# Score and value products of the windowed-attention stacks in smaller TensorE tiles, and four banks for transposed scores in the causal phase

### What is the reference?

```python
def local_attention(q, k, v):                 # 16 heads of 64, windows of 32
    bk2, bv2 = look(bk), look(bv)             # each window sees the one before and itself: 64 keys
    sim = einsum('bhwie,bhwje->bhwij', bq, bk2) * 8.0
    sim = where((it < jb) | (it > jb + 32) | (jb == -1), -max, sim)
    return einsum('bhwij,bhwje->bhwie', softmax(sim, -1), bv2)

for i in range(6):
    x = attn_layer(shift_tokens(x), Wqkv[i], q_scale[i], k_scale[i], Wo[i]) + x
    x = ffn_layer(shift_tokens(x), ln_g[i], ln_b[i], W1[i], b1[i], W2[i], b2[i]) + x
```

### Which lines change?

`qT` loses its zeros: a score matmul takes one head and one window, 64 rows by 32 weight columns by 64 keys, at one of eight positions in the array; there are 64 of them to a tile in place of 32, the even heads' results lie in one PSUM bank and the odd heads' in the other. `aT` loses its zeros as well: a value matmul takes one head, one pair of windows and 64 rows by 64 weight columns by 32 queries, at one of four positions; there are 64 in place of 32, and the wait for `vB` moves ahead of both halves. ScalarE moves `qT` and `aT` in one instruction of 128 partitions each instead of two of 64. The inverse deviations are spread over the partitions by transposes in place of matmuls with the identity. The memsets of `qT` and `aT` go. In the causal phase the score units are 512 columns (40 to a head in place of 24) in three single banks, the ring of transposed scores has four banks in place of three, and a round's fourth transposed unit is issued ahead of the value products instead of behind them.

```diff
--- before.py
+++ after.py
@@ -237,9 +237,9 @@
         self.lnb = sb("lnb", [P, DEPTH])
         self.mask = sb("mask", [P, 2, P], BF16)
         self.carry_w = sb("carry_w", [P, 1])
-        self.qT = sb("qT", [P, HP, 4, 2, WIN])
+        self.qT = sb("qT", [P, HP, P])
         self.kT = sb("kT", [P, 2, HP, WIN + P])
-        self.aT = sb("aT", [P, HP, 2, 2, 2, WIN])
+        self.aT = sb("aT", [P, 2, HP // 2, 2, 2, WIN])
         self.vA = sb("vA", [P, 2, INNER])
         self.n2 = sb("n2", [P, 2 * HEADS, 2])
         self.consts, self.rope_in = g.sem("f_consts"), g.sem("f_rope_in")
@@ -280,8 +280,6 @@
 
     def preset(self, pool):
 
-        self.nc.gpsimd.memset(self.qT[:, :, :, :, :], 0.0)
-        self.nc.gpsimd.memset(self.aT[:, :, :, :, :, :], 0.0)
         self.nc.gpsimd.memset(self.kT[:, 1, :, :], 0.0)
         self.nc.gpsimd.memset(self.vA[:, 1, :], 0.0)
         self.nc.gpsimd.memset(self.n2[:, :, :], 1e-24)
@@ -490,9 +488,8 @@
                     if S4:
                         pe.wait_ge(oT_sb, T - 2)
                     for t in range(2):
-                        mm = nc.tensor.matmul(ps[2][:, CH + t * P:CH + t * P + P],
-                                              xr[:, t:t + 1].to_broadcast([P, P]), g.ident[:, :],
-                                              start=True, stop=True, skip_group_check=True)
+                        mm = nc.tensor.transpose(ps[2][:, CH + t * P:CH + t * P + P],
+                                                 xr[:, t:t + 1].to_broadcast([P, P]), g.ident[:, :])
                     mm.then_inc(xr_mm, 1)
 
                 def key_product():
@@ -545,16 +542,20 @@
                         m = mask[r, 1 if first else 0, :].rearrange("p (a n) -> p a n", a=1)
                         nc.tensor.matmul(out, pick, m.to_broadcast([r.stop - r.start, 4, P]),
                                          start=True, stop=False, skip_group_check=True)
-                    for b in range(2):
-                        for hp in range(4 * b, 4 * b + 4):
-                            for wg in range(2):
-                                for u in range(2):
-                                    w = 2 * wg + u
-                                    mm = nc.tensor.matmul(
-                                        ps[0][64 * u:64 * u + 64, hp * P + wg * 64:hp * P + wg * 64 + 64],
-                                        qT[:, hp, w, :, :].rearrange("p a b -> p (a b)"),
-                                        kT[:, 1 - e, hp, WIN * w:WIN * w + 2 * WIN],
-                                        start=False, stop=(u == 1), skip_group_check=True)
+                    for hq in range(4):
+                        for wg in range(2):
+                            for u in range(2):
+                                for hx in range(2):
+                                    hp, w = 4 * hx + hq, 2 * wg + u
+                                    for h2 in range(2):
+                                        r = slice(64 * h2, 64 * h2 + 64)
+                                        at = 64 * u + 32 * hx
+                                        col0 = h2 * CH + hq * P + wg * 64
+                                        mm = nc.tensor.matmul(
+                                            ps[0][at:at + WIN, col0:col0 + 2 * WIN],
+                                            qT[r, hp, WIN * w:WIN * w + WIN],
+                                            kT[r, 1 - e, hp, WIN * w:WIN * w + 2 * WIN],
+                                            start=False, stop=True, skip_group_check=True)
                     mm.then_inc(s_mm, 1)
 
                 def weight_transposes():
@@ -613,20 +614,21 @@
                     mm.then_inc(v_mm, 1)
 
                 def attend():
+                    pe.wait_ge(vB_dma, 32 * (T - 1))
                     pe.wait_ge(aT_sb, T - 1)
+                    pe.nop(nofuse=True)
                     for u, through in ((1, oA_mm), (0, o_mm)):
                         v = vA if u else vB
-                        if u == 0:
-                            pe.wait_ge(vB_dma, 32 * (T - 1))
                         for hp in range(HP):
                             for h2 in range(2):
                                 h = 2 * hp + h2
-                                out = ps[2][64 * h2:64 * h2 + 64, hp * P:hp * P + P]
-                                mm = nc.tensor.matmul(
-                                    out.rearrange("p (a b i) -> p a b i", a=2, b=2)[:, :, u, :],
-                                    v[:, e, h * DH:h * DH + DH],
-                                    aT[:, hp, u, h2, :, :].rearrange("p a b -> p (a b)"),
-                                    start=True, stop=True, skip_group_check=True)
+                                for wg in range(2):
+                                    r = slice(64 * wg, 64 * wg + 64)
+                                    col0 = wg * CH + hp * 64 + u * WIN
+                                    mm = nc.tensor.matmul(
+                                        ps[2][64 * h2:64 * h2 + 64, col0:col0 + WIN],
+                                        v[r, e, h * DH:h * DH + DH], aT[r, h2, hp % 4, u, hp // 4, :],
+                                        start=True, stop=True, skip_group_check=True)
                         mm.then_inc(through, 1)
 
                 def first_product():
@@ -716,12 +718,8 @@
                 def queries_out():
                     act.wait_ge(qT_mm, T)
                     wait(act, s_mm, T - 1)
-                    for h2 in range(2):
-                        r = slice(64 * h2, 64 * h2 + 64)
-                        last = nc.scalar.activation(
-                            qT[r, :, :, h2, :].rearrange("p a b c -> p (a b) c"),
-                            ps[0][r, :].rearrange("p (a c) -> p a c", c=WIN), ACT.Copy)
-                    last.then_inc(qT_sb, 1)
+                    nc.scalar.activation(qT[:, :, :].rearrange("p a b -> p (a b)"), ps[0][:, :], ACT.Copy
+                                         ).then_inc(qT_sb, 1)
 
                 def query_squares():
                     act.wait_ge(q_rot, T + 1)
@@ -742,12 +740,8 @@
                 def weights_out():
                     act.wait_ge(aT_mm, T - 1)
                     wait(act, o_mm, T - 2)
-                    for wg in range(2):
-                        r = slice(64 * wg, 64 * wg + 64)
-                        last = nc.scalar.activation(
-                            aT[r, :, :, :, wg, :].rearrange("p a b c d -> p (a b c) d"),
-                            ps[2][r, :].rearrange("p (a c) -> p a c", c=WIN), ACT.Copy)
-                    last.then_inc(aT_sb, 1)
+                    nc.scalar.activation(aT[:, :, :, :, :, :].rearrange("p a b c d e -> p (a b c d e)"), ps[2][:, :],
+                                         ACT.Copy).then_inc(aT_sb, 1)
 
                 def centred_squares():
                     act.wait_ge(xc_done, G - 1)
@@ -767,7 +761,8 @@
                 def output_out():
                     act.wait_ge(o_mm, T - 1)
                     wait(act, y_mm, T - 2)
-                    nc.scalar.activation(oT[:, :, :].rearrange("p a b -> p (a b)"), ps[2][:, :], ACT.Copy
+                    nc.scalar.activation(oT[:, :, :].rearrange("p a (b c) -> p a b c", b=2),
+                                         ps[2][:, :].rearrange("p (b a c) -> p a b c", b=2, c=2 * WIN), ACT.Copy
                                          ).then_inc(oT_sb, 1)
 
                 def values_out():
@@ -1383,7 +1378,7 @@
         self.vh = sb("vh", [P, 2, TILES, self.MV])
         self.qs = sb("qs", [P, self.NBUF, SEQ], BF16)
         self.ks = sb("ks", [P, self.NBUF, SEQ], BF16)
-        self.mpart = sb("mpart", [P, 2, 2, TILES])
+        self.mpart = sb("mpart", [P, 2, TILES, 4])
         self.loaded, self.zeroed = g.sem("ca_loaded"), g.sem("ca_zeroed")
 
     def load(self, sp):
@@ -1424,8 +1419,8 @@
     place = {i: (q, s) for q in range(NG) for s, i in enumerate(tiles_of[q])}
     pos = {i: q * CH + s * P for i, (q, s) in place.items()}
 
-    s_units = [(i, hf, min((i + 1) * P, (hf + 1) * 2 * CH) - hf * 2 * CH)
-               for i in range(JT) for hf in range(2) if (i + 1) * P > hf * 2 * CH]
+    s_units = [(i, quarter, min((i + 1) * P, (quarter + 1) * CH) - quarter * CH)
+               for i in range(JT) for quarter in range(4) if (i + 1) * P > quarter * CH]
     NSU = len(s_units)
 
     def valid(j, q):
@@ -1435,7 +1430,7 @@
     NTU = sum(len(r) for r in rounds)
     before_round = [sum(len(r) for r in rounds[:j]) for j in range(JT + 1)]
 
-    weight = [cols // P for i, hf, cols in s_units]
+    weight = [cols // P for i, quarter, cols in s_units]
     PER_HEAD = sum(weight)
     done_by = []
     n_done, w_done = 0, 0
@@ -1590,7 +1585,7 @@
                     if q == rounds[j][0]:
                         wait(act, pv_mm, r - 1)
                     n = valid(j, q) * P
-                    nc.scalar.activation(pt[:, r % 2, q, 0:n], ps[:, 4 + slot_after["unit", r, q] % 3, 0:n], ACT.Exp
```

(59 more changed lines are left out.)

### What does the profiler show before the change?

One profiled execution on the slowest core, in us unless ns is written; L12 is line 12 of the kernel. 1 busy time (PEld: TensorE's weight loads), 2 busy tenths in 40 slices (PEclk: granted clock), 3 DMA queues, 4 the chain that ended last, 5 costly groups with the idle time before them and its releaser, 6 DMA issues. The chain is left out here.

```text
span 4204.3 us, 104437 instructions
## 1 busy us (share of the span) xinstructions
PE 3928.1 (93%) x42696; PEld 2751.0 (65%) x42696; DVE 3272.6 (78%) x4401; ACT 3110.0 (74%) x4045; POOL 2109.2 (50%) x1199
## 2 busy tenths in 40 slices
PE   6899999999999999957888869999999999999997
PEld 4577777777777777742333347777777777777775
DVE  4788888888888888746777558888888888888884
ACT  1688888888888888823666738888888888888884
POOL 1566666666666666510000036666666666666662
PEclk8999999999999999977999989999999999999998
DMA  2211111111111111110010022111111121111110
GB/s 76 67 40 34 60 34 50 45 34 55 40 34 60 34 35 35 33 41 31 26 35 26 20 73 60 34 50 45 34 55 39 35 60 34 50 45 34 36 34 25
DMA packets 96177, 177.75 MB, mean 42 GB/s; under 512 B 19708, under 2 KB 62200, under 8 KB 93944
## 3 DMA queue, kind: packets, MB, share of 16 engines
q1 hardware_dynamic: 93784, 172.53, 13.5%
q10 hardware_dynamic: 2080, 0.79, 0.1%
HBM read 54.38 MB, written 4.26 MB: 14 GB/s over the span
## 5 line engine op out<-in xcount | busy, mean ns | idle before, releaser
L1077 POOL TENSOR_TENSOR f_prob<-f_prob,f_sinv 128x1024 f32<-128x1024 f32 x192 | 365.4, 1903 | 850.9 <-DVE f_sinv L902 850.9
L1088 POOL TENSOR_TENSOR f_kn<-f_rot,f_ny 128x1024 f32<-128x1024 f32 x192 | 564.0, 2938 | 435.9 <-DVE f_ny L945 435.6
L747 ACT ACTIVATE f_aT<-f_ps 64x1024 f32<-64x1024 f32 x384 | 390.9, 1018 | 183.7 <-PE f_ps L569 176.9
L848 DVE TENSOR_TENSOR f_rot<-f_ps,f_tab 128x1024 f32<-128x1024 f32 x384 | 460.6, 1220 | 76.0 <-PE f_ps L510 38.6
L897 DVE TENSOR_REDUCE f_ssum<-f_prob 128x16 f32<-128x1024 f32 x192 | 234.2, 1220 | 347.8 <-ACT f_prob L791 347.8
L1593 ACT ACTIVATE ca_pt<-ca_ps 128x256 f32<-128x256 f32 (+3 forms) x928 | 328.4, 425 | 237.9 <-PE ca_ps L1618 152.4
L1081 POOL TENSOR_TENSOR f_rot<-f_rot 128x1024 f32<-128x1024 f32 x192 | 455.0, 2370 | 36.1 <-DVE f_rot L856 36.1
L856 DVE TENSOR_TENSOR f_rot<-f_ps,f_tab 128x1024 f32<-128x1024 f32 x384 | 465.3, 1212 | 0.0
L1083 POOL TENSOR_TENSOR f_rot<-f_rot 128x1024 f32<-128x1024 f32 x192 | 453.9, 2364 | 0.5 <-DVE f_rot L856 0.4
L721 ACT ACTIVATE f_qT<-f_ps 64x1024 f32<-64x1024 f32 x384 | 390.1, 1016 | 71.7 <-PE f_ps L484 69.5
L1767 DVE TENSOR_REDUCE ca_mpart<-ca_ps 128x1 f32<-128x1024 f32 (+7 forms) x384 | 338.4, 909 | 129.0 <-PE ca_ps L1634 66.3
(11 more groups left out here) (176 smaller groups left out, 8377.9 us busy)
## 6 DMA issues: line engine op xcount, KB each, us to landing
f_vB<-f_vA SPq DMA_DIRECT2D x192, 384.0 KB, 3.6
f_vB<-f_vA SPq DMA_DIRECT2D x192, 128.0 KB, 3.4
f_w_qkv<-in_Wqkv SPq DMA_DIRECT2D x12, 1536.0 KB, 8.5
f_xst<-za SPq DMA_DIRECT2D x192, 64.0 KB, 1.8
f_w_o<-in_Wo SPq DMA_DIRECT2D x12, 512.0 KB, 5.3
f_w<-in_W SPq DMA_DIRECT2D x12, 341.0 KB
f_rope<-in_rope SPq DMA_DIRECT2D x2, 1536.0 KB, 13.1
parts_scratch<-ca_part SPq DMA_DIRECT2D x6, 512.0 KB, 2.6
```

Source lines behind the costliest of these rows:

```text
L747: last = nc.scalar.activation(aT[r, :, :, :, wg, :].rearrange("p a b c d -> p (a b c) d"), ps[2][r, :].rearrange("p (a c) -> p a c", c=WIN ...
L848: nc.vector.tensor_tensor(rot1[:, x, :].rearrange("p (h d) -> p h d", d=DH), src, cos.to_broadcast([P, HEADS, DH]), ALU.mult)
L1077: nc.gpsimd.tensor_tensor(heads(prob[:, e, :]), heads(prob[:, e, :]), each_head(sinv[:, :]), ALU.mult).then_inc(a_done, 1)
L1088: nc.gpsimd.tensor_tensor(heads(kn[:, e, :]), heads(rot1[:, 1, :]), each_head(ny[:, HEADS:2 * HEADS]), ALU.mult).then_inc(k_n, 1)
```

### How fast was the old version?

| | us |
|---|---|
| median of three runs | 4206.59 |
| profiled execution, its own time | 4206.1 |
| its span in the trace | 4204.3 |
| TensorE matmul (PE) busy | 3928.1 (93%) |
| TensorE weight load (PEld) busy | 2751.0 (65%) |
| VectorE (DVE) busy | 3272.6 (78%) |
| ScalarE (ACT) busy | 3110.0 (74%) |
| GpSimd (POOL) busy | 2109.2 (50%) |

### Faster or slower?

The kernel now needs 2.6% less time.

| | before | after |
|---|---|---|
| median, us | 4207.78 | 4102.28 (4086.19 to 4109.29) |
| ratio, 95% interval | 1 | 0.9736 (0.9697 to 0.9775) |
| span of the profiled execution, us | 4204.3 | 4095.5 |

A forecast was written before the change was run, and what follows sets the result against it. TensorE was taken to bound the stacks: 1.35 us a tile, 260 us over 192 tiles, 80% kept. With the causal phase, 4206 - 208 - 22 = 3976 us, 8 in 10 between 3870 and 4100.

The forecast's parts named there:

- The rival: Stacks: many more small loads and matmuls are limited by issue, 1 us more a tile, about 4390 us; slower 0.11.
- The scores: Score matmuls in the stacks: eight positions, streaming halves, smaller weight loads; from 2.08 to 1.1 us a tile, 1.0 saved.
- The value products: Value matmuls in the stacks, about 2.3 us a tile: limited by weight loads, so only 0.2 us a tile saved.
- Spreading the roots: Spreading of inverse deviations in the stacks: its records halve, 0.15 us a tile saved.
- The slack of VectorE: Stacks: TensorE can shed some 2 us a tile before VectorE binds; 80% of savings kept, 208 us.
- The causal phase: Causal phase: a fourth bank takes some of TensorE's 107 us idle, 40 smaller reductions give some back; 22 us saved.

### Why was the prediction wrong?

**Main cause.** The forecast took TensorE's array as the limit of every pair of tiles in the stacks, and kept 80% of its savings, 208 us. It put the supply of instructions at nothing, and that step failed. Between the stacks' first and last spreading the gain was 67 us (29.8 and 37.5). A pair of tiles is one step of a layer's walk, 8 to a layer: the first four are written out, the others a loop, whose first pass is new to TensorE too. The 3 pairs in 8 whose instructions TensorE repeats from its loop went from 34.96 to 33.08 us, 1.88 saved; had all 8 pairs of the 12 layers gained that, the stacks would have given 96 x 1.88 = 180 us. The 5 pairs in 8 whose instructions are new went from 34.87 to 35.10: they gave nothing. The change puts 64 loads and matmuls in place of 32 into each of two steps (scores and value products), and in new code the value products stop for about 1 us, on nothing that another engine does (32.6 us in 1500, 31 times). After eight of these stops the granted clock fell to half for about 3.5 us, some 14 us more. With TensorE's loop written out the changed kernel lost 47 us more, its formerly repeated pairs going to 34.49 us, while the same edit of the kernel before cost nothing (4207.32 against 4208.54). With the value products and their copies alone put back to what they were, 32 matmuls a tile, the kernel took 4061.24 us in place of 4102.28 and the gaps fell to 4.9 us.

That it is the arrival of instructions is inferred from these three runs and from where the gaps stand. The queue q8 carries TensorE's instructions, since writing out TensorE's loop alone took it from 5.70 to 8.72 MB and, in the kernel before, from 3.74 to 5.59. The 3.02 MB more are 36 pairs of some 1290 records (matmuls and loads), by estimate 65 bytes a record, so that a packet of 16.4 KB holds about 250 of them; and most gaps in new code lie 2, 3 or 5 times about 250 records apart (499 to 501, 751 to 757, 1250 to 1264). No single gap was matched with a single transfer.

The Trainium skill, page "Runtime: NRT & Kernel Launch", section "Instruction fetch mechanics", says that an engine's instructions come in blocks of 16 KiB, 256 of them, fetched ahead, and that this is mostly hidden. This trace agrees on the block (5.70 MB in 348 packets, 16.4 KB each, and gaps at multiples of about 250 records). It does not agree that the fetch is hidden where a step takes 256 records in 1.5 to 2.1 us, and the section's preference for unrolled code is turned round here: the loop's repeats are the faster pairs.

**The rival.** The forecast's strongest way to the other side was that issue of the doubled records would cost 1 us more a tile, about 4390 us in all. In repeated pairs that was wrong: the scores fell from 2.08 to 1.49 us a tile. In new pairs something of that size happened, about 2 us a pair between new and repeated, through supply and not through the rate of issue.

**The scores** were to fall by 1.0 us a tile; they fell by 0.59. The estimate of 1.1 us took the time to go with streaming and weight columns. With half the keys left out the step still took 1.29 us of 1.49, so most of a record's time does not go with its keys: 128 records at about 8.5 ns and the last one's end make the 1.29. The mechanism, more matmuls side by side, was right: twice the records, as long on average (225 ns against 224), fit into less time.

**The value products** were to gain 0.2 us and gained nothing (1.15 and 1.10 us a half before, 1.14 and 1.11 after). The reason given, that weight loads bind, fits: with 32 weight columns in place of 64 a half took 0.72 us. (That edit halves the partitions of the result as well, so it is not proof.) What the forecast left out is that a step that gains nothing then only adds records.

**Spreading the roots** (the inverse deviations, by transposes) was 0.15 us a tile in the forecast. From its start to that of the key transposes behind it, a repeated pair went from 0.67 to 0.22 us, 0.23 a tile: right in kind, larger by half.

**The slack of VectorE.** The forecast let TensorE shed some 2 us a tile before VectorE binds, and kept 80%. In repeated pairs VectorE shows as one wait of 0.4 to 0.5 us a pair, for `f_xn` ahead of the first feed-forward product, which was not there before: about a fifth of the 2.3 us that such a pair would otherwise have saved. So the 20% was about right at 0.94 us saved a tile. The 2 us were too many: with half sizes in scores and value products the steps of a repeated pair lost 1.9 us more and the pair 0.6 (33.08 to 32.49), with waits for VectorE's `f_xn` and GpSimd's `f_prob` in their place, so that TensorE shed no more than about 1.2 us a tile.

**The causal phase** was to give 22 us; with its change alone the kernel gained 43. Before, TensorE's weight loads waited 219.3 us for the exponentials to free one of three banks; after, mostly for the maxima (whole phase in both kernels, before first):

```profile
PEld ca_ps L1670 <- ACT ca_pt L1593: 219.3, 433, 1.5
```

```profile
PEld ca_ps L1626 <- DVE ca_mpart L1752: 157.1, 302, 0.8
```

The phase went from 585.8 to 546.3 us, although VectorE's work grew from 399.6 to 412.0. In the trace before it lies between 1860 and 2446 us, and not in the 1800 to 2350 that the forecast read; TensorE idled 105.6 us of it, nearly the 107 of the forecast, and 89.8 after. So most of the gain is not idle time: with matmuls overlapping, TensorE's busy time fell from 480.4 to 456.3. The step that failed is the size of the return, 22 against 43: the 40 smaller reductions added 12 us of busy time, and with one bank more the wait for ScalarE gave way to a shorter one for VectorE. How much of this is the bank and how much the earlier fourth unit was not tried.

### What carries over to other kernels?

When a change splits matmuls into more and smaller ones, count records for each microsecond in the densest step, and look whether that code is new or repeated: the saving seen in a loop's repeats need not hold in written-out code. Split only the steps that the split makes shorter: the scores fell by 0.59 us a tile, the value products by nothing, and leaving the latter alone was worth 41 us. Where periods differ in one trace, line them up with the program's text before looking for a slow engine.

### What was not expected of the hardware?

A load with its matmul on rotating positions took about 8.5 ns, at 32 moving columns and 32 weight columns, on eight positions as on four. An engine can idle with all operands there: 1.10 us in the midst of 64 records of one step. Stops of 0.87 to 1.60 us were followed eight times by some 3.5 us at half the granted clock, and other stops as long were not. And 32 weight columns fewer took a half of the value products from 1.14 to 0.72 us, with the same 64 records.
